# Cross-attention and a routed FFN on one core: the Silu products turned by TensorE, and routing's one-hot maps by short compares

## What was changed

It does four things. (1) `hid` is turned by six TensorE transposes per tile (`turn_h`) into PSUM; ScalarE copies the high part from there and VectorE the low part. `down` runs one tile behind `gate_up` instead of two, and its last matmul covers 128 rows instead of 64. (2) The one-hot maps are made by 64 short compares on VectorE, and each map matmul waits for its own pair; GpSimd's multiply of the map is gone. (3) The last weight norm (`norms(G - 1)`, `move_norms(G - 1)`) stands behind the counts, and ScalarE's exp ahead of its last square. (4) The expert's number of a tile is loaded once, in the middle of the tile before, and the loops of ScalarE and VectorE are unrolled.

```diff
-ZS = 3
+ZS = 5
 # SyncE
-            for t in range(TILES):
-                if t > 1:
-                    sp.wait_ge(y_prod, t - 1)
-                sp.wait_ge(hlo_ready, t + 1)
-                sp.dma_start_transpose(ht[t % 2], h_rows[:, t % 2]).then_inc(h_turned[t % 2], 16)
 # GpSimd
-            pool.wait_ge(route, COL_STEP)
-            pool.tensor_tensor(a_tok..., a_hot..., tok16[:]..., ALU.mult).then_inc(parts, 1)
 # ScalarE
-            for i in range(2):
-                for half in range(2):
-                    squares(G - 1, i, half)
-            shorten(G - 1)
+            squares(G - 1, 0, 0)
+            squares(G - 1, 0, 1)
+            squares(G - 1, 1, 0)
             act.wait_ge(route, 9)
             act.activation(rt("e", (NT,)), rt("d", (NT,)), ACT.Exp).then_inc(dexp, 1)
+            squares(G - 1, 1, 1)
+            shorten(G - 1)
...
-                act.wait_ge(hid_ready, 2 * t + 2 + FIRST)
-                if turn is not None:
-                    act.wait_ge(h_turned[s], 16 * turn)
-                act.activation(h_rows[:, s, 0:I], hid, ACT.Copy).then_inc(hhi_ready, 1)
+                act.wait_ge(th_prod, t + 1)
+                act.activation(ht_hi, ps_h[:, 0:IC * P]..., ACT.Copy).then_inc(hth_ready, 1)
 # VectorE
             link(dve.tensor_scalar(r2_i32...), dve.tensor_scalar(r3_i32...))
+            move_norms(G - 1)
             link(dve.tensor_copy(row[:], r2_i32[:]), dve.tensor_copy(col[:], r3_i32[:]))
-            link(dve.tensor_tensor(a_hot, iota16..., col..., ALU.is_equal))
-            for k in range(TOPK):
-                link(dve.tensor_tensor(b_hot[k], iota16..., row..., ALU.is_equal))
+            for i in range(NI):
+                dve.tensor_scalar(a_tok[:, i], iota16[:, 0:TC], col[:, i:i + 1], tok1[:, i % NT:i % NT + 1],
+                                  ALU.is_equal, ALU.mult).then_inc(route, 1)
+                dve.tensor_scalar(b_hot[i // NT][:, i % NT], iota16[:], row[:, i:i + 1], None, ALU.is_equal)\
+                    .then_inc(route, 1)
...
-            for half in range(KC):
-                low(E - 2, half)
+            dve.tensor_tensor(a_hot, iota16..., col..., ALU.is_equal).then_inc(route, 1)
+            low(E - 2, 0)
             z_low(0)
...
+                    if c == 1:
+                        last = dve.scalar_tensor_tensor(hid[:, I:I + P - IL], pg[:, 3, CW - IL:CW],
+                                                        uinv_tile[:, t:t + 1], gate[:, I - IL:I], ...)
...
-            def rows_low(t, s):
+            def turned_low(t):
                 at_last = (IC - 1) * P
-                dve.wait_ge(hhi_ready, t + 1)
-                dve.tensor_tensor(h_rows[:, s, I:I + IL], hid[:, at_last:], h_rows[:, s, at_last:I], ALU.subtract)
-                dve.tensor_tensor(h_rows[:, s, I + IL:], hid[:, 0:at_last], h_rows[:, s, 0:at_last],
-                                  ALU.subtract).then_inc(hlo_ready, 1)
+                dve.wait_ge(hth_ready, t + 1)
+                dve.tensor_tensor(ht_lo..., ps_h[:, 0:at_last], ht_hi[:, 0:IC - 1]..., ALU.subtract)
+                dve.tensor_tensor(ht_hi[IL:, IC - 1], ps_h[IL:, at_last:at_last + P], ht_hi[IL:, IC - 1],
+                                  ALU.subtract).then_inc(htl_ready, 1)
 # VectorE, first tiles and loop
             hidden(0); z_low(1); turned_low(0); down_low(0)
+            hidden(1); z_low(2); down_low(1)
             # the weights' map is copied from PSUM and scaled
+            weigh(0)
+            turned_low(1)
+            for t in range(2, TILES):
+                hidden(t)
+                if t + 1 < TILES:
+                    z_low(t + 1)
+                if t < E:
+                    down_low(t)
+                weigh(t - 1)
+                turned_low(t)
+                if t == 2:
+                    low(E - 2, 1)
+                if 4 <= t < 4 + KC:
+                    low(E - 1, t - 4)
 # TensorE
-            norms(G - 1)
             # rank and count matmuls
+            norms(G - 1)
             for i in range(NI):
-                if i == NT:
-                    pe.wait_ge(route, HOT_STEP)
+                pe.wait_ge(route, ROW_STEP + 2 * (i + 1))
                 last = pe.matmul(ps_p[:, 0, 0:TC], b_hot[i // NT][:, i % NT], a_tok[:, i], ...)
...
+            def turn_h(t):
+                pe.wait_ge(hid_ready, 2 * t + 2 + FIRST)
+                pe.wait_ge(hth_ready, t)
+                pe.wait_ge(htl_ready, t)
+                for c in range(IC):
+                    last = pe.transpose(ps_h[:, c * P:(c + 1) * P], hid[:, c * P:(c + 1) * P], ident[:])
+                last.then_inc(th_prod, 1)
 # in gate_up(t, e, turned)
                 for c in range(4):
+                    if c == 2 and t + 1 < TILES:
+                        e_next = expert_of(t + 1)
+                        if turned is not None:
+                            turn_h(turned)
 # in down(t, e)
-                pe.matmul(ps_y[:, 0:D], ht_hi[0:IL, IC - 1], rows(1, IC - 1, IL), ...)
+                pe.matmul(ps_y[:, 0:D], ht_hi[:, IC - 1], rows(1, IC - 1), ...)
 # order of the tiles
+            pe.wait_ge(dsum_moved, 1)
+            e_of.append(gate_up(1, e_of[1], turned=0))
             turn_z(2)
             # the weights' map, 32 matmuls
+            pe.wait_ge(w_ready, 1)
+            pe.wait_ge(dlo_done, 1)
+            down(0, e_of[0])
+            turn_h(1)
             for t in range(2, TILES):
-                gate_up(t, expert_of(t))
+                e_of.append(gate_up(t, e_of[t]))
                 turn_z(t + 1)
-                down(t - 2, t % 2, (t - 2) // 2, expert_of(t - 2))
-            for t in range(TILES - 2, TILES):
-                down(t, t % 2, t // 2, expert_of(t))
+                down(t - 1, e_of[t - 1])
+                turn_h(t)
+            down(TILES - 1, e_of[TILES - 1])
```

More of the change, by code:

```diff
@@ L57 @@
 HALF_RANGE = 8192.0
-LOOPS = (TILES - 3) // 2
-ZS = 3
-M_STEP, W_STEP, ROW_STEP, COL_STEP, HOT_STEP, E_STEP, INV_STEP, U_STEP = 13, 17, 29, 30, 32, 38, 41, 46
+ZS = 5
+M_STEP, W_STEP, ROW_STEP, HOT_STEP, E_STEP, COL_STEP, INV_STEP, U_STEP = 13, 17, 29, 93, 99, 100, 103, 108
 SW = IC * D
 HID_DOWN = 2.0 ** -6
-EARLY = E
 FIRST = 1
-CONST_A, CONST_B, CONST_C = 7, 20, 31
+CONST_A, CONST_B, CONST_C = 7, 19, 30
 LO_UNIT = 4096.0
@@ L159, in block_kernel @@
         gate = cut(I, region_b)
-        hid = cut(I, region_b)
-        h_rows = cut(2 * I, region_b).bitcast(F16).rearrange("p (s n) -> p s n", s=2)
+        hid = cut(IC * P, region_b)
+        ht_hi = cut(IC * P // 2, region_b).bitcast(F16).rearrange("p (c n) -> p c n", c=IC)
+        ht_lo = cut((IC - 1) * P // 2, region_b).bitcast(F16).rearrange("p (c n) -> p c n", c=IC - 1)
         a_w = cut(NI * TC, region_b).bitcast(F16).rearrange("p (i c n) -> p i c n", i=NI, c=2)
@@ L190, in block_kernel @@
         logits = sb("logits", [P, NT, E])
-        HP = 2 * IC - 1
         y_out = xn[:, 0:2]
-        ht = [v.bitcast(F16).rearrange("p (c n) -> p c n", c=HP)
-              for v in (z_s[:].rearrange("p a n -> p (a n)")[:, 0:I],
-                        head_work[:, 0:I])]
         wsq = sb("wsq", [P, 2, 2])
@@ L219, in block_kernel @@
         iota16 = sb("iota16", [P, P], F16)
-        tok16 = sb("tok16", [P, NT], F16)
-        row = sb("row", [P, NI], F16)
-        col = sb("col", [P, NI], F16)
+        row = sb("row", [P, NI])
+        col = sb("col", [P, NI])
         tri = sb("tri", [P, E, E])
@@ L247, in block_kernel @@
         pg = psum[:, 0:4]
+        ps_h = psum[:, 4:6].rearrange("p b n -> p (b n)")
         ps_y = psum[:, 6]
@@ L263, in block_kernel @@
         z_stored = [sem(f"z_stored{i}") for i in range(2)]
-        waited = sem("waited")
         const_done = sem("const_done")
@@ L327, in block_kernel @@
         hid_ready = sem("hid_ready")
-        hhi_ready = sem("hhi_ready")
-        hlo_ready = sem("hlo_ready")
-        h_turned = [sem(f"h_turned{i}") for i in range(2)]
+        th_prod = sem("th_prod")
+        hth_ready = sem("hth_ready")
+        htl_ready = sem("htl_ready")
         y_prod = sem("y_prod")
@@ L529, in _ @@
             pool.wait_ge(parts, 3)
-            pool.wait_ge(route, COL_STEP)
[L531 to L534, removed]
             pool.wait_ge(x1_stored, 16 * G)
+            for i in range(2):
+                pool.wait_ge(z_stored[i], 16 * (G // 2))
             def weights_in_tiles(c, w):
@@ L541, in _ @@
             pool.wait_ge(idx_ready, 1)
-            for i in range(2):
-                pool.wait_ge(z_stored[i], 16 * (G // 2))
             def gather(t):
@@ L578, in down_scales @@
                 pool.tensor_scalar(dinv[:], dinv[:], 1.0 / HALF_RANGE, None, ALU.mult).then_inc(dscale_ready, 1)
-            for t in range(ZS):
+            for t in range(3):
                 gather(t)
             down_scales()
+            pool.wait_ge(route, COL_STEP)
             weights_in_tiles(0, whi16[:])
             weights_in_tiles(1, wlo)
-            for t in range(ZS, ZS + 3):
```

(154 more changed lines are left out.)

1 line of the change is left out of this document (removed).

## The computation

```python
x = x + cross_attention(layernorm(x), ctx)
z = layernorm(x)
probs = softmax(z @ w_router.T)                  # 8 experts
topw, topi = top_k(probs, 2)
topw = topw / sum(topw)
gate = silu(einsum('th,eih->eti', z, w_gate))    # I = 704, H = 256
up = einsum('th,eih->eti', z, w_up)
down = einsum('eti,ehi->eth', gate * up, w_down)
x = x + einsum('eth,te->th', down, combine)      # combine: topw at topi
```

## Baseline

| what | value |
|---|---|
| time, median of 3 | 433.26 us (431.89 to 434.73) |
| the profiled execution: time, span | 431.43 us, 429.7 us |
| busy: PE, DVE, ACT, POOL | 361.6, 259.2, 210.3, 153.1 us |
| PE busy, granted clock, 160 to 180 us | 8.35 of 20 us, clock 0.5, then 0.7 |
| PE busy, granted clock, 280 to 340 us | 59.21 of 60 us, clock 1.00 |
| PE busy, granted clock, 340 to 400 us | 59.38 of 60 us, clock 1.00 |
| PE busy, granted clock, 400 to 430 us | 14.91 of 30 us, clock 0.81 |
| ACT, 152.95 to 170.52 us | squares of the down weights, two weight parts, a table load: no gap |

### One profiled run, no edit

One profiled execution on the slowest core, in us unless ns is written; L12 is line 12 of the kernel. 1 busy time (PEld: TensorE's weight loads), 2 busy tenths in 40 slices (PEclk: granted clock), 3 DMA queues, 4 the chain that ended last, 5 costly groups with the idle time before them and its releaser, 6 DMA issues.

```text
span 429.7 us, 8915 instructions
## 1 busy us (share of the span) xinstructions
PE 361.6 (84%) x2575; PEld 239.3 (56%) x2575; DVE 259.2 (60%) x522; ACT 210.3 (49%) x335; POOL 153.1 (36%) x249
## 2 busy tenths in 40 slices
PE   3799999999784312889999999999999999999960
PEld 2354566645543211467666766777667776677740
DVE  4777565887978778689766444544445444454410
ACT  1267568786664598475563434343343433334300
POOL 7332030040230045924444444344444444442221
PEclk9899999999999555899999999999999999999986
DMA  8996011020111690165458777575555665565620
GB/s 286 424 424 256 2 50 50 0 93 8 49 51 49 244 390 15 38 104 93 86 93 111 117 107 106 83 105 106 104 101 101 104 112 105 99 97 91 93 38 0
DMA packets 73333, 49.29 MB, mean 115 GB/s; under 512 B 58992, under 2 KB 69488, under 8 KB 72272
## 3 DMA queue, kind: packets, MB, share of 16 engines
q1 hardware_dynamic: 65376, 38.80, 34.0%
q0 software_dynamic: 7488, 9.32, 14.2%
q10 hardware_dynamic: 432, 0.66, 0.5%
HBM read 26.31 MB, written 9.31 MB: 83 GB/s over the span
## 4 chain that ended last, share of the span: by engine, by line
PE 72%; DVE 14%; issue 5%; ACT 4%; DMA 2%; POOL 0%; ACTq 0%; DVEq 0%; SPq 0%; POOLq 0%
PE psum L1372 33%; PE psum L1187 5%; PE psum L1387 5%; PE psum L1389 5%; PE psum L1388 5%; PE psum L1172 4%; DVE gu L894 3%; PE psum L1199 3%; PE psum L1228 2%; PE psum L1357 2%; PE psum L1391 2%; PE psum L1241 2%; PE psum L1253 2%; PE psum L1189 1%; DMA z_s<-region_b 1%
## 5 line engine op out<-in xcount | busy, mean ns | idle before, releaser
L1372 PE MATMUL psum<-gu,region_b 128*128 x936 | 148.1, 315 | 7.0 <-DVE region_b L943 2.6
L1372 PEld LDWEIGHTS psum<-gu,region_b 128*128 128x128 f16 x936 | 90.0, 98 | 58.0 <-issue 12.5
L557 POOL DMA_INDIRECT out<-xn,s_idx x39 | 63.0, 1616 | 95.8 <-DVE xn L1074 69.8
L1065 DVE SCALAR_TENSOR_TENSOR region_b<-psum,uinv_tile,region_b 128x352 f32<-128x352 f32 x78 | 44.8, 582 | 77.5 <-PE psum L1372 77.4
L771 ACT ACTIVATE region_b<-psum,inv_tile 128x352 f32<-128x352 f32 x78 | 43.0, 553 | 73.8 <-PE psum L1372 73.8
L548 POOL DMA_INDIRECT region_b<-z_rows,g_idx x39 | 43.0, 1104 | 49.6 <-PE psum L1357 41.9
L763 ACT ACTIVATE region_b<-psum 128x256 f16<-128x256 f32 x39 | 14.9, 383 | 52.0 <-PE psum L1357 52.0
L781 ACT ACTIVATE region_b<-region_b 128x704 f16<-128x704 f32 x39 | 30.7, 788 | 9.9 <-DVE region_b L1065 9.8
L1187 PE MATMUL psum<-region_a 128*128 128x512 f32 x64 | 33.4, 604 | 1.4 <-ACT region_a L642 0.7
L1081 DVE TENSOR_TENSOR region_b<-region_b 128x640 f16<-128x640 f32 x39 | 31.9, 819 | 0.0
L1387 PE MATMUL psum<-region_a,z_s 128*128 x100 | 28.0, 280 | 3.6 <-DMA z_s<-region_b 2.6
(11 more groups left out here) (212 smaller groups left out, 574.8 us busy)
## 6 DMA issues: line engine op xcount, KB each, us to landing
gu<-in_w_gu SPq DMA_DIRECT2D x8, 1408.0 KB, 20.2
region_a<-in_w_dn SPq DMA_DIRECT2D x8, 768.0 KB, 9.8
region_b<-in_x SPq DMA_DIRECT2D x4, 512.0 KB, 6.5
out<-region_b SPq DMA_DIRECT2D x4, 512.0 KB, 3.2
z_rows<-z_s SPq DMA_DIRECT2D x4, 512.0 KB, 3.0
region_b<-z_rows,g_idx POOLq DMA_INDIRECT x39, 2.9
out<-xn,s_idx POOLq DMA_INDIRECT x39, 3.9
z_s<-region_b SPq DMA_TRANSPOSE x20, 3.6
```

What stands on the lines that cost most here:

```text
L557: pool.indirect_dma_start(out=out, out_offset=bass.IndirectOffsetOnAxis(ap=s_idx[:, t:t + 1], axis=0), in_=y_out[:, t % 2], in_offset=None ...
L1065: dve.scalar_tensor_tensor(hid[:, c * CW:(c + 1) * CW], pg[:, 2 + c, 0:CW], uinv_tile[:, bass.ds(t, 1)], gate[:, c * CW:(c + 1) * CW], ALU ...
L1372: last = pe.matmul(pg[:, c, 0:CW], z[:, k], gu[:, bass.ds(e, 1), part, k, c * CW:(c + 1) * CW] .rearrange("p o n -> p (o n)"), start=(k == ...
```

## Forecast, written ahead of the run

The prediction took TensorE to bound the kernel from the third tile on. It summed 433.3 + 17 (loop) - 5 (end) - 1.3 (routing) + 4 (first tiles) = 448 us, range 440 to 455.

## Measured

| | before | after |
|---|---|---|
| time, median of 4 | 433.36 us (431.89 to 434.73) | 453.35 us (449.94 to 453.80) |
| the profiled execution: time, span | 431.43 us, 429.7 us | 453.8 us, 452.1 us |

The account below looks back on a forecast made before the run.

Parts of the forecast that it names:

- The loop: Tile loop from the third tile: net 0.4 to 0.55 us longer per tile, over some 36 tiles 14 to 20 us.
- the price of the transposes: Tile loop: six float32 transposes per tile added to TensorE cost about 0.65 to 0.7 us.
- what the gaps between TensorE's blocks give back: Tile loop: earlier expert load shrinks the 0.31 us gap by 0.1 to 0.2; the 0.1 before the last matmul may go.
- The end: Last tile: TensorE transposes and two copies replace a 5.19 us wait for the DMA transpose; about 5 us back.
- the clock: At the end: TensorE idles too briefly to fall to the half clock, part of the about 5 us back.
- Routing: Routing: the map comes some 3 us earlier, of which 1 to 1.5 us are kept; -1.3 in the sum.
- 64 short compares of about 0.1 us: Routing: one-hot maps of 2.3 and 4.31 us become 64 short compares of about 0.1 us.
- The counts ahead of the norm: Routing: the counts no longer wait for the norm; with the short compares the map comes some 3 us earlier.
- ScalarE was not last either: Routing: ScalarE's squares, table load and weight parts end last, so only 1 to 1.5 us are kept.
- The first tiles: First tiles: reordered down(0) and tile 1's silu wait, so TensorE idles 3 to 5 us more; +4 in the sum.
- The prediction's case for the other side: Whole kernel: gaps and row switch worth 0.4 us per tile, transposes pack tighter; only gains at both ends remain, 430 us.

## Review

### Why the prediction was right, and where it missed

The main cause is what the prediction named: the tile loop is bound by TensorE, and the change gives TensorE six float32 transposes per tile in place of a DMA transpose that nothing waited for there. They cost 0.66 us per tile. With five of the six left out from the third tile on, and all other work of the change kept, the kernel took 434.69 us instead of 453.35, and the step from tile to tile fell from 6.31 to 5.76 us. Over 39 tiles the transposes are 25.7 us, an estimate by this price, more than the 20.0 us that the kernel lost: in the loop the change also gave part back.

Point by point. A stretch's length before and after is read from one profiled execution of each kernel, and these two lie 22.4 us apart, not 20.0.

- **The loop, forecast +14 to +20 us; the profiles show +10.8 us over 35 steps.** The mechanism held and the price of the transposes too (0.65 to 0.7 forecast). The term that was mis-sized is what the gaps between TensorE's blocks give back: forecast 0.1 to 0.3 us per tile, about 0.2 in the sum, it is 0.31 to 0.35, since the step grew from 5.96 to 6.31 us where the loop is even and by 0.31 us on average (221.73 less 210.90 us over 35). The prediction gave the parts of it to a 64-row matmul and to the load of the expert's number between the blocks. In the kernel before, with the 64-row matmul alone made a 128-row one, the time was 432.21 us, no change; with the expert's number also loaded once in the middle of the block before, it was 419.54 us and the step 5.65 us. The load held the block, and hid what the rows might give. That kernel keeps its DMA transposes, and 5.65 us is TensorE's step without a gap, so they held nothing there. So the change carried, inside a loss, what was worth 13.9 us by itself. The early load alone was not tried, so its share against the rows is open.
- **The end, forecast -5 us, was -4.9 us in the profiles, and that is luck.** Counted from the last gate-and-up block, 1.9 us of it are a down block that now runs ahead of the cut, in the first tiles; 3.0 us were gained. The forecast took the whole 5.19 us of the DMA transpose on the last tile's path as the gain, but TensorE idled 2.21 us ahead of its last down block in the changed kernel, waiting for the copies out of PSUM, where it had idled 2.62 us before. More came from the clock, as the prediction had said: the last down block ran at the full clock (matmuls 0.11 us apart, 0.21 before), which is 1.7 us, and the 1.1 us that TensorE had idled between two earlier down blocks went.
- **Routing, forecast -1.3 us, missed.** The step that failed is "64 short compares of about 0.1 us": one took 0.18 us from start to start, 11.7 us in all against 8.2 us for the three long ones with their contention. The counts ahead of the norm did bring the slots 1.4 us earlier, but the token list came 1.7 us later. With the list late, ScalarE was not last either: it idled 3.4 us, and TensorE waited 5.3 us for the first gathered rows, against 4.2 before. The compares of 128 elements lasted 0.24 us and those of 40 elements 0.28 us, so the length of the operation is not what costs (those of 40 elements do two operations each, so the two are not alike in all else). By the Trainium skill, page "VectorE: DVE Perf Modes", section on the TRN2 errata, an operation with its source in SBUF pays a fixed extra latency that a small tile cannot spread; the trace agrees.
- **Whether short or long compares are better is open.** With the long ones put back into the changed kernel the time was 451.10 us (448.36 to 453.36), not told apart from 453.35: the late norm had put GpSimd's scale steps beside VectorE's long compares, operations of 6 elements took 2.2 and 2.3 us, and the map was late again.
- **The first tiles, forecast +4 us, cost more.** From the token list to tile 3 the changed kernel needed 11.5 us more. The forecast was 3 to 5 us of idle time; ahead of these tiles' gate-and-up and down blocks TensorE idled 8.5 us against 4.0 before, so that size held. What it priced at nothing is the rest. A down block more (1.9 us, which the end then lacks) and the turns of three tiles (2.6 us: 0.66 at full clock, 1.28 for the one at half clock) are work that moved here. And TensorE fell to the half clock after its 4.5 us wait for the copy of the weights' map, so the down block took 3.6 us instead of 1.9. A part of the idle time had a cause that was not foreseen: two 8-element operations of VectorE took 2.28 and 2.02 us, as long as GpSimd's two map operations beside them. With GpSimd made to wait for VectorE the kernel took 450.20 us, a range that overlaps the changed kernel's; with the map's copy also ahead of a down weight's low part, 446.32 us, which does not. That is 7.0 us of the 20.0 us lost, from the order of work alone; in the traces 5.3 us of it stand between tile 0's gate-and-up block and tile 3's (25.4 us instead of 30.6).
- **The stretch ahead of the router's logits, forecast no change, took 3.2 us more in the profile.** It took 147.2 to 147.5 us in three traces of kernels with the old program and 147.5 to 150.5 us in five with the changed one, at the same code. Why is open, and so is how much of it is in the 20.0 us.

On the GpSimd wait the Trainium skill, page "SBUF — State Buffer", section "Who interferes with whom", says that a VectorE instruction with two inputs in SBUF contends with a GpSimd instruction that reads SBUF for the port pair that the two engines share, and that this pair is an exclusive lock. The traces agree: the two long operations of VectorE each read two inputs in SBUF, and the reciprocal between them, with one input, took its usual 0.20 us while GpSimd was busy.

The forecast of 448 us was 5 us low, and that it was not further off is in part luck, as its errors cancelled: in the profiles the loop was 6.2 us cheaper than forecast, while the first tiles were 7.5 us dearer, routing 3.0 us and the stretch ahead of the router's logits 3.2 us. The prediction's case for the other side, 430 us, leaves its own +4 us of the first tiles out. It needed transposes that pack tighter than in the rows before, and they did not: six took 0.66 us.

### What to carry to other kernels

Where one engine is busy for 59 of 60 us, work moved onto it costs its full length, however short each piece; leave a transpose with a DMA queue that nothing waits for. To take it to TensorE only at the tail, where its latency shows, would follow from these rows, but was not tried. When a change brings several parts, time the small ones alone: here one register load, moved by half a tile and in company with a 128-row matmul that gave nothing by itself, was worth 3.3%. Check which small operations of VectorE run beside GpSimd's long ones, and where TensorE's idle time is followed by matmuls at the half clock, which took 0.21 us each here instead of 0.11. When a term of a forecast agrees with a stretch of a profile, check that the stretch holds the same work before and after.

### What the runs showed of the hardware

- A load of a register on TensorE between two blocks of matmuls, ahead of the block that uses it, stood in a gap of 0.31 to 0.44 us between the last matmul of one and the first of the next, and shortening the work ahead of it by 0.1 us only lengthened that gap. In the middle of a block of 24 matmuls the same load showed no gap (0.11 us from matmul to matmul across the blocks).
- VectorE and GpSimd stretched each other, whichever came second: 8-element operations of VectorE to 2.28 and 2.02 us beside GpSimd's of 2.33, and 6-element operations of GpSimd to 2.21 and 2.29 us beside VectorE's of 2.29.
- The length of one idle time did not decide TensorE's clock. It kept the full clock over idle times of 2.62 and 2.70 us ahead of blocks of the first tiles and of 2.21 us ahead of the last down block, and fell to the half clock in one of 4.52 us. But in the kernel before it also fell after an idle time of 2.62 us ahead of the last down block (matmuls 0.21 us apart), which followed 1.9 us of matmuls behind another idle time of 1.1 us. In the kernel whose GpSimd maps came later, with 4.52 us of idle time too, the first matmuls still started 0.11 to 0.12 us apart and the later ones 0.21 us: the clock fell just after work had begun again.
- Float32 transposes of 128 by 128 followed each other at 0.11 us, as down matmuls of 256 columns do, at a granted clock of 1.00.
